# The node front carried inside two edge stages, and the scatter of source rows moved

**Profile.** How to read it: one execution, slowest core, us unless ns; L and a number is a source line. 1 busy time by engine, 2 the same in 40 slices (tenths; PEclk the granted TensorE clock), 3 DMA queues, 4 the chain that set the end, 5 groups by cost and what they waited for, 6 DMA issues and landing times. The chain is left out here.

```text
span 5103.4 us, 69687 instructions
## 1 busy us (share of the span) xinstructions
PE 3725.8 (73%) x13248; PEld 2134.2 (42%) x13248; DVE 3049.8 (60%) x10071; ACT 2553.4 (50%) x4685; POOL 1624.9 (32%) x1614
## 2 busy tenths in 40 slices
PE   6776399966443344433989998979998979997762
PEld 1122188844333322332544554434444434444652
DVE  6998488856533456654444445864555874335874
ACT  0133177734444466333654444645554644666873
POOL 0377400046477701776700001420000420002437
PEclk8798699977766666676999999989999999997555
DMA  0333234434433343333975556857556865446873
GB/s 26 98 112 104 40 116 125 127 88 108 103 98 105 101 125 110 80 87 86 276 219 180 183 181 205 266 178 221 203 203 206 274 193 182 153 154 197 271 230 112
DMA packets 692749, 781.54 MB, mean 153 GB/s; under 512 B 174614, under 2 KB 396534, under 8 KB 692516
## 3 DMA queue, kind: packets, MB, share of 16 engines
q1 hardware_dynamic: 635814, 677.34, 43.5%
q0 software_dynamic: 49600, 89.68, 6.3%
q10 hardware_dynamic: 7200, 13.11, 0.7%
HBM read 475.86 MB, written 307.38 MB: 153 GB/s over the span
## 5 line engine op out<-in xcount | busy, mean ns | idle before, releaser
L816 POOL DMA_INDIRECT gs_hs<-scratch_hr,gs_ix x200 | 210.7, 1054 | 1396.4 <-DMA gs_ix<-scratch_index 1350.6
L2438 DVE COPY pbn_z<-pbn_p 128x512 f32<-128x512 f32 (+1 forms) x294 | 202.8, 690 | 591.0 <-PE pbn_p L2407 590.8
L2407 PE MATMUL pbn_p<-pbn_y,l_w 128*128 128x512 f32 x1176 | 550.9, 591 | 0.0
L2358 ACT ACTIVATE pbn_y<-pbn_p,norm 128x512 f32<-128x512 f32 (+1 forms) x588 | 423.2, 769 | 180.9 <-PE pbn_p L2398 180.8
L2058 PE MATMUL gs_p<-gs_h,l_w1e 128*128 128x512 f32 (+1 forms) x784 | 363.1, 606 | 54.9 <-ACT gs_h L2070 29.9
L2398 PE MATMUL pbn_p<-pbn_h,l_w1e 128*128 128x512 f32 (+1 forms) x784 | 370.7, 596 | 19.8 <-ACT pbn_h L2343 19.8
L2407 PEld LDWEIGHTS pbn_p<-pbn_y,l_w 128*128 128x128 f32 x1176 | 223.1, 190 | 279.0 <-issue 270.7
L2544 POOL TENSOR_TENSOR rn_x<-rn_x,bias_rows 128x512 f32<-128x512 f32 x98 | 124.3, 1268 | 641.0 <-DMA rn_x<-scratch_x 640.9
L2100 DVE BATCH_NORM_STATS2 node_stats<-gs_p 128x512 f32 (+1 forms) x392 | 247.5, 683 | 105.3 <-PE gs_p L2058 105.3
L611 POOL DMA_INDIRECT rk_bi<-scratch_bounds,rk_ki x200 | 196.6, 983 | 248.2 <-DMA rk_ki<-scratch_keys_i 187.6
L816 POOL DMA_INDIRECT e_xs<-in_x,e_ix x100 | 103.6, 1036 | 537.4 <-DMA e_keep<-scratch_keep_d 481.4
(11 more groups left out here) (435 smaller groups left out, 9391.0 us busy)
## 6 DMA issues: line engine op xcount, KB each, us to landing
scratch_zb<-pbn_z SPq DMA_DIRECT2D x194, 256.0 KB
scratch_hr<-pbn_r SPq DMA_DIRECT2D x194, 256.0 KB, 2.4
scratch_x<-e_xo SPq DMA_DIRECT2D x100, 256.0 KB
df_x<-in_x SPq DMA_DIRECT2D x97, 256.0 KB, 2.9
scratch_x<-df_x SPq DMA_DIRECT2D x97, 256.0 KB
pbn_x<-scratch_x SPq DMA_DIRECT2D x97, 256.0 KB, 2.7
gs_zn<-scratch_zb SPq DMA_DIRECT2D x97, 256.0 KB, 5.7
pbn_z<-scratch_zb SPq DMA_DIRECT2D x97, 256.0 KB, 2.8
```

Of the source, the lines that this page charges most:

```text
L816: pool.indirect_dma_start(out=out[:, g, :], out_offset=None, in_=table, in_offset=bass.IndirectOffsetOnAxis(ap=ix[:, g * NIX + k:g * NIX + ...
L2358: act.activation(y[:, s, k, 0:n], p1[s % 2][k][:, 0:n], ACT.Relu, scale=norm1[:, 0, k:k + 1], bias=norm1[:, 1, k:k + 1]).then_inc(own_a, o ...
L2407: last = pe.matmul(p2[s % 2][:, 0:n], env.w2[:, i, k, :], y[:, s, k, 0:n], start=k == 0, stop=k == 1)
L2438: v.tensor_copy(z2[:, s, 0:n], p2[s % 2][:, 0:n]).then_inc(written, 1)
```

**Old kernel.**

| | before |
|---|---|
| median of 3 runs | 5114.1 us (5107.3 to 5115.45) |
| profiled execution | 5105.06 us, span 5103.4 us |
| TensorE busy / mean granted clock | 3725.8 us (73%) / 0.828 |
| VectorE busy | 3049.8 us (60%) |
| ScalarE busy | 2553.4 us (50%) |
| GpSimd busy | 1624.9 us (32%) |

**Task.**

```
x1  = layernorm(x  + L0(x));   L0: agg = segment_sum(edge_weight*x[src], dst); relu((x+agg) @ W1 + b1) @ W2 + b2
x2  = layernorm(x1 + L1(x1));  L1: f = ssp(edge_attr @ We1 + be1) @ We2 + be2; msg = (x1 @ Wn)[dst] * f
                                   agg = segment_sum(msg, src); x1 + ssp(agg @ W2 + b2) @ W3 + b3
x3  = layernorm(x2 + L2(x2));  L2: msg = concat(x2[dst], x2[src]-x2[dst]) @ W.T + b; segment_max(msg, dst), 0 if none
out = layernorm(x3 + L3(x3));  L3: h = x3 @ W_atom + b_atom; three times:
                                   z = (1+eps)*h + segment_sum(relu(h[src]+ea), dst)
                                   h = relu(bn(relu(bn(z @ W1 + b1)) @ W2 + b2)); at the end h @ W_out + b_out
```

**Patch.**

`dense_front` goes. `edge_layer1` also runs the front's chunks 0 to 49 and `edge_layer2` its chunks 50 to 97, two chunks per edge group, woven by `blend`; there a step marked `True` is one of the edge group's and runs in every second step. The front's own code is unchanged but has one PSUM bank for its product (`two=False`) in place of two, and the edge stages give up one bank each. `edge_layer2` stores the rows of the sources as a second dense block of x3 and no longer scatters them; `first_states` gathers from that block, keeps all gathered rows in SBUF, and the first column pass over the slots scatters them on GpSimd. The Gram matrix takes each source once by a factor (`once`), at the cost of four more activations per group.

```diff
+def blend(st, nodes, every, *stages):
+
+
+
+
+    span = every * NS
+    most = max(lag for lag, *_ in stages)
+
+    def group(k):
+        for h in range(span):
+            for lag, fn, *edges in stages:
+                at = h - lag
+                if edges and at % every == 0:
+                    chunk, turn, slot, limit = NS * k + at // every, k + at // span, at // every % NS, CH
+                elif not edges:
+                    chunk, turn, slot, limit = span * k + at, every * k + at // NS, at % NS, nodes
+                else:
+                    continue
+                if not isinstance(k, int) or 0 <= chunk < limit:
+                    fn(chunk, turn, slot)
+    even, last = -(-most // span), min((nodes - 1) // span, (CH - 1) // NS)
+    for k in range(even):
+        group(k)
...
-def edge_layer1(nc, env, D):
+def edge_layer1(nc, env, A, D, base, nodes):
+        nf = Front(nc, env, A, D, Mem(nc, ctx, "f1"), base, nodes, False)
...
-        td, te, pe1, pf, px = (m.ps(n) for n in ("td", "te", "pe1", "pf", "px"))
-        (filled, ranks_in, got, stored, sent, turned, copied_x, copied_e, hidden, softened, filtered, projected, multiplied,
+        tde, pe1, pf, px = (m.ps(n) for n in ("tde", "pe1", "pf", "px"))
...
-                pipeline(Steps(sp, own), CH, NS, (6, store), (0, load), (1, load_ranks))
+                nf.begin_loads(sp)
+                blend(Steps(sp, own), nodes, 2, (0, nf.load(sp)), (12, store, True), (0, load, True),
+                      (2, load_ranks, True), (7, nf.store(sp)))
+                nf.end_stores(sp)
...
-                pipeline(Steps(pool, own), CH, NS, (0, gather), (3, send), (0, gather_src))
+                blend(Steps(pool, own), nodes, 2, (0, gather, True), (6, send, True), (0, gather_src, True))
...
-                pipeline(st, CH, NS, (3, finish), (2, product), (1, filt), (0, copy))
+                nf.begin_vector(v)
+                blend(st, nodes, 2, (3, nf.invert(v)), (3, nf.mix(v)), (2, copy, True), (4, nf.invert2(v)),
+                      (4, nf.mask(v)), (4, filt, True), (4, nf.offset(v)), (3, nf.sample2(v)), (6, finish, True),
+                      (5, product, True), (3, nf.weigh2(v)), (2, nf.sample(v)), (2, nf.weigh1(v)))
...
-                pipeline(st, CH, NS, (3, root), (1, soft), (0, copy))
+                blend(st, nodes, 2, (3, nf.root(act)), (1, copy, True), (1, nf.relu(act)), (4, nf.root2(act)),
+                      (6, root, True), (0, nf.copy(act)), (3, soft, True), (5, nf.norm(act)))
...
-                pipeline(Steps(pe, own), CH, NS, (2, project), (1, hide), (0, turn))
+                pe.wait_ge(nf.one_col, 1)
+                blend(Steps(pe, own), nodes, 2, (1, nf.hide(pe)), (0, nf.turn(pe)), (2, hide, True), (6, nf.gram(pe)),
+                      (4, project, True), (0, turn, True), (1, turn_edges, True), (2, nf.project(pe)))
...
-def edge_layer2(nc, env, D):
+def edge_layer2(nc, env, A, D, base, nodes):
+        nf = Front(nc, env, A, D, Mem(nc, ctx, "f2"), base, nodes, False)
...
+        xu, once = m.sb("xu", NS, G, F), m.sb("once", NS, G)
-        ta, tb, pm, tr = m.ps("ta"), m.ps("tb"), m.ps("pm"), [m.ps("tr0"), m.ps("tr1")]
+        ta, tb, pm, tr = m.ps("ta"), m.ps("tb"), m.ps("pm"), m.ps("tr")
...
+                    sp.dma_start(rows4(D["x3"], c, N + EP), xu[:, s, :, :]).then_inc(stored[s], 16)
...
-                def send(c, j, s):
-                    pool.wait_ge(normed, c + 1)
-                    pool.wait_ge(rows_in[s], 16 * (j + 1))
-                    pool.sem_inc(own, 1)
-                    for g in range(G):
-                        k = g * NIX + IX_OUT_S
-                        pool.indirect_dma_start(
-                            out=D["x3"], out_offset=bass.IndirectOffsetOnAxis(ap=ixs[:, s, k:k + 1], axis=0),
-                            in_=xg[:, s, g, 0:F], in_offset=None, bounds_check=N - 1, oob_is_err=False)\
-                            .then_inc(sent[s], 16)
-                pipeline(Steps(pool, own), CH, NS, (0, gather), (6, send))
-                for s in range(NS):
-                    pool.wait_ge(sent[s], 16 * G * uses(s))
+                blend(Steps(pool, own), nodes, 2, (0, gather, True))
...
+                blend(st, nodes, 2, (3, nf.invert(v)), (3, nf.mix(v)), (2, scan, True), (3, subtract, True),
+                      (4, nf.invert2(v)), (3, select, True), (4, nf.mask(v)), (0, differ, True), (4, nf.offset(v)),
+                      (3, nf.sample2(v)), (4, measure, True), (5, scale, True), (3, nf.weigh2(v)), (2, nf.sample(v)),
+                      (2, nf.weigh1(v)))
...
-                        act.wait_ge(stored[s], 16 * j)
-                        act.wait_ge(sent[s], 16 * G * j)
+                        act.wait_ge(stored[s], 32 * j)
                         act.wait_ge(grammed, c + 1 - NS)
                     norm_rows(act, vv[:, s, 0:G], sd[:, s, 0:G], off[:, s, 0:G], xo[:, s])
-                    norm_rows(act, vv[:, s, G:2 * G], sd[:, s, G:2 * G], off[:, s, G:2 * G], xg[:, s, :, 0:F])\
-                        .then_inc(normed, 1)
+                    norm_rows(act, vv[:, s, G:2 * G], sd[:, s, G:2 * G], off[:, s, G:2 * G], xu[:, s])\
+                        .then_inc(own_a, one(st))
+                    act.wait_ge(own_a, steps(st))
+                    for g in range(G):
+                        last = act.activation(xg[:, s, g, 0:F], xu[:, s, g, :], ACT.Copy, scale=once[:, s, g:g + 1])
+                    last.then_inc(normed, 1)
...
+                blend(st, nodes, 2, (3, nf.root(act)), (1, copy, True), (5, root, True), (1, nf.relu(act)),
+                      (2, bias, True), (4, nf.root2(act)), (0, nf.copy(act)), (6, apply, True), (5, nf.norm(act)))
...
+                blend(Steps(pe, own), nodes, 2, (1, nf.hide(pe)), (0, nf.turn(pe)), (3, back, True), (7, gram, True),
+                      (6, nf.gram(pe)), (0, turn, True), (1, mix, True), (2, nf.project(pe)))
...
+                    gather4(pool, xs[:, c, :, :], D["x3"], ix[:, c, :], IX_SRC_X, got[c % NS])
...
+            if slots and i == 0:
+                @block.gpsimd
+                def _(pool):
+                    for c in range(CH):
+                        for g in range(G):
+                            k = g * NIX + IX_OUT_S
+                            pool.indirect_dma_start(
+                                out=D["x3"], out_offset=bass.IndirectOffsetOnAxis(ap=env.ix[:, c, k:k + 1], axis=0),
+                                in_=env.xs[:, c, g, :], in_offset=None, bounds_check=N - 1, oob_is_err=False)\
+                                .then_inc(sent[c % NS], 16)
+                    for s in range(NS):
+                        pool.wait_ge(sent[s], 16 * G * uses(s))
...
-            dense_front(nc, env, A, D)
             edge_layer0(nc, env, A, D)
-            edge_layer1(nc, env, D)
+            edge_layer1(nc, env, A, D, 0, 2 * CH)
             keep_rows(nc, env, D)
             source_layer1(nc, env, D)
-            edge_layer2(nc, env, D)
+            edge_layer2(nc, env, A, D, 2 * CH, DC - 2 * CH)
```

More of the change, by code:

```diff
@@ L135, in weave, with unrolled @@
     for k in range(last, (max(chunks - 1, (CH - 1) * NS) + most) // span + 1):
+        group(k)
+def unrolled(chunks, slots, *stages):
+    for h in range(chunks + max(lag for lag, _ in stages)):
+        for lag, fn in stages:
+            if 0 <= h - lag < chunks:
+                fn(h - lag, (h - lag) // slots, (h - lag) % slots)
+def blend(st, nodes, every, *stages):
[15 more added lines that the diff above has]
+    for k in range(even):
+        group(k)
+    begun = st.base + st.n
+    group(even)
+    per = st.base + st.n - begun
+    with st.eng.Fori(even + 1, last) as k:
+        st.base, st.n = begun + (k - even) * per, 0
+        group(k)
+    st.base, st.n = begun + (last - even) * per, 0
+    for k in range(last, (max(nodes - 1, (CH - 1) * every) + most) // span + 1):
         group(k)
@@ L377 @@
 ROW = F + 12
-NIX = 9
-(IX_SRC, IX_DST, IX_SRC_D, IX_DST_D, IX_SRC_S, IX_DST_S, IX_OUT_D, IX_OUT_S, IX_SRC_R) = range(NIX)
+NIX = 10
+(IX_SRC, IX_DST, IX_SRC_D, IX_DST_D, IX_SRC_S, IX_DST_S, IX_OUT_D, IX_OUT_S, IX_SRC_R, IX_SRC_X) = range(NIX)
 NFL = 4
@@ L711, in _ @@
                 pick(IX_SRC_R, td[:, :], slotn[:, :], srcc[:, :], 0)
+                pick(IX_SRC_X, td[:, :], slotn[:, :], slot[:, :], N + EP)
                 put(IX_DST_D, d_vd)
@@ L1097, in copy @@
                 def copy(c, j, s):
-                    v.wait_ge(turned, c + 1)
-                    v.tensor_copy(et[:, s, :], te[:, :]).then_inc(copied_e, 1)
+                    v.wait_ge(turned_e, c + 1)
+                    v.tensor_copy(et[:, s, :], tde[:, :]).then_inc(copied_e, 1)
                 def filt(c, j, s):
@@ L1148, in copy @@
                     act.wait_ge(turned, c + 1)
-                    act.activation(xt[:, s, :], td[:, :], ACT.Copy).then_inc(copied_x, 1)
+                    act.activation(xt[:, s, :], tde[:, :], ACT.Copy).then_inc(copied_x, 1)
```

(74 more changed lines are left out.)

7 lines of the change are left out of this document (4 added, 3 removed).

**Predicted.** The fullest engine queue plus hand-overs was to bound each woven stage: GpSimd, 17 us a group, then VectorE, 17.5. 5114 - 442 + 50 + 57 + 17 + 4 = 4800, put at 4815 us for imperfect interleaving, range 4745 to 4910.

**Effect.** Run time went up by 2.3%.

| | before | after |
|---|---|---|
| median | 5114.77 us (4 runs) | 5232.34 us (5229.2 to 5235.57, 4 runs) |
| ratio | | 1.0228, interval 1.0207 to 1.0248 |
| span of the profiled execution | 5103.4 us | 5227.3 us |
| node front as a stage | 442 us | none; `edge_layer1` starts 433 us earlier |
| `edge_layer1` | 400 us | 618 us |

The kernel became slower by 118 us. The stages add up to it: -433 + 218 + 285 + 18 + 32 = +120 us, of 124 us between the two spans. Everything behind the first slot pass starts 120 us later (the first load of the following pass at 2826.4 in place of 2706.4 us).

A forecast was written before the change was run, and what follows sets the result against it.

The forecast's parts named there:

- the step that failed: Both woven edge stages: the largest per-engine sum of busy time sets a group, 15.4 us of GpSimd, then 15.6 of VectorE.
- a little for hand-overs: Woven edge stages: allowance above the largest busy sum, 17 us a group for 15.4, and 17.5 for 15.6.
- the ends of the stages: Filling and draining of the woven stages: 25 us in the first, 35 us in the second.
- 442 us were booked: Node front as a stage of its own: the change removes its 442 us outright.
- The rival that the prediction named: Woven edge stages: no overlap, they give back all 442 us, scatter adds 17, 5131 us; slower by over 0.2%: chance 0.03.
- The single PSUM bank: First woven stage: one buffer for the front's product in place of two, a reason for 17 us a group.
- 17 us were forecast for the first slot pass: First slot pass, 116 us before: the moved scatter's 100 issues need 128 us and a few to land, plus 17.
- 4 for the slot stage: First slot stage: the wider index and its single index load, plus 4 us.

**Why the prediction was wrong.**

It forecast 4815 us (4745 to 4910), and the kernel took 5232 us against 5115 before, a ratio of 1.0228.

**The main cause.** The weaving put the front's product at the end of TensorE's step, behind all edge work, and VectorE's sample of it (its layer-norm statistics) at the end of VectorE's, while ScalarE's root of the sample and VectorE's mix, which uses that root, open the next step. So between two roots there was a round trip: mix and, behind it, an edge copy on VectorE, then TensorE's edge steps and behind them the product, then the sample, then the next root. In one group of the first woven stage this took 12.2 us, and each of the three engines stood idle in turn. The other half of that group took 10.3 us, with ScalarE busy nearly without a gap. With TensorE's product alone moved ahead of the edge steps, nothing else touched, the kernel took 5027.8 us, 205 us less, 1.6% faster than before the change.

**What bounds the stages: the step that failed.** The prediction added the busy times per engine, 15.4 us of GpSimd, 13.6 of ScalarE, 13.3 of VectorE, 14.4 of TensorE, and took 17 us a group for the largest of them and a little for hand-overs; in the second stage 15.6 us of VectorE and 17.5. The sums held: per group the first stage shows 13.4 us of ScalarE, 14.0 of VectorE and 14.7 of TensorE busy (335.5, 349.9 and 368.7 us over 25), the second 16.0 of VectorE. The groups took 23.0 and 25.5 us. Taking the largest sum of busy time as the bound was the step that failed; in the first woven stage one half of a group was bound by the round trip through three in-order queues and the other by ScalarE's queue alone, with every engine at or below 60% over the stage. Over 25 and 24 groups the two misses are 150 and 192 us of the 417 us by which the forecast fell short; the ends of the stages make up the rest of their 618 and 683 us against 450 and 455 forecast. Of the 417 us the better order of TensorE's queue takes back 205; that kernel is still 213 us above the forecast.

**What the removal of the front gives.** 442 us were booked, and the stages behind it started 433 us earlier. The two woven stages gave back 218 + 285 = 503 us.

**The rival that the prediction named.** No overlap at all, 4.5 us a chunk and 5131 us, was given 3 chances in 100. That is nearly what came in the first stage (8.2 us for two chunks, 9.0 alone). The second was worse than no overlap: 11.3 us more than before, and 13.4 more than the same stage without its scatters took alone. The rival deserved far more: the lags in the diff show, without a time, that the product stands last in TensorE's step and root and mix first in the next.

**The single PSUM bank** was named as a reason for 17 in place of 15.4 us. With a second bank for the front and the order as it was, the kernel took 5226.7 us: no effect. With TensorE's product moved ahead, the second bank brought 5012.7 against 5027.8 us, with overlapping intervals. The Trainium skill, "Perfetto Trace Analysis", section "Matmuls", advises that independent matmul groups rotate through different PSUM banks so that one is read while the next is computed. In this case that was worth some 15 us if anything, and only with the better order. In both runs the edge work gave a further bank up for it, with all waits kept. That the edge work shares banks at all was not tested by a run; in 400 us of the first woven stage TensorE waited 2.4 us, and its weight load 6.3 us, for the copy that frees the shared transpose bank.

**The softplus.** ScalarE's block of 5.2 us looked like the other half of the ring. With exponential and logarithm left out, 5.1 us less of ScalarE's work a group, the stage gained 1.2 us a group (31 us in all, 5201.3 us), as VectorE's queue in that half is nearly as long.

**The scatter.** 17 us were forecast for the first slot pass and 4 for the slot stage; they grew by 32 and 18. The 128 us of issues were right (127.6), but the pass has some 10 us ahead of the first issue and 10 behind the last, which the forecast set against a pass of 116 us that already held them. Why the slot stage grew by 18 us stays open. On the other side, without its four scatters per group and without the front, the second edge stage took 340 in place of 398 us. With the scatter moved and the front left alone the kernel took 5107.3 us, ratio 1.0002, so this half of the change is neutral.

**What stays open.** With TensorE's product moved ahead a group still takes 20.5 and 20.0 us, 3.5 and 2.5 more than assumed. VectorE's edge steps moved ahead of root and mix, with TensorE's queue left alone, gave 5153.5 us, 79 less, all of it in the second stage. The second woven stage was read from its waits, not step by step. Both orders together, or the sample moved ahead in VectorE's queue, were not tried; that the rest is the same ring is read from the waits and not shown by a run.

The Trainium skill, "Perfetto Trace Analysis", section "Optimization Strategy", says that a kernel whose regimes load different engines may gain from interleaving them. The runs bear out the "may": the same interleaving gave 5232 us in one order of TensorE's queue and 5028 us in another. "PSUM — Partial Sum Buffer", section "Engine vs sequencer instructions", also of the Trainium skill, has the queues of ScalarE and VectorE as strictly first in, first out. The trace agrees: the edge copy, whose input TensorE had finished before its 7.6 us of idle time, started at 1304.44 us, behind the mix at 1303.39 us and the root it waits for.

**What to carry to other kernels.**

Before two loops are woven into one set of in-order queues, write down for each engine where in its step the other loop's work stands, and follow one item through all queues: the period is at least that round trip, whatever the busy sums say. A product that another engine waits for goes ahead of the filler work in its queue, not behind it. Where the steps alternate between kinds of work, add the slowest path of each kind (here 12.2 + 10.3 us) and not the mean over both. When all engines show 50 to 60% busy in a stage, try the order first: here it was worth 205 us, where a second bank for the product was worth 6 and 15 us, with overlapping intervals, and cheaper instructions on ScalarE 31.

**What the runs showed of the hardware.**

TensorE's granted clock fell in its idle stretches, and the work right behind them was slow. In one group of the first woven stage TensorE was idle for 7.55 us up to 1305.17 us. The granted clock (the third number from the end) was 0.50 at the end of the idle time and in the first work behind it, the level of 1.2 GHz, and 1.00, that of 2.4 GHz, from 1308.8 us on:

```profile
1303.00:1305.00 2.00, 0.00 (x0) 0.00 (x0) 1.78 (x6) 2.00 (x7) 1.59 (x2) 0.50 0.77 218
1305.20:1307.20 2.00, 2.00 (x3) 0.97 (x4) 1.69 (x9) 1.01 (x3) 1.47 (x2) 0.50 0.95 278
1308.80:1310.60 1.80, 1.80 (x17) 1.64 (x15) 0.33 (x4) 0.00 (x0) 0.64 (x1) 1.00 0.82 238
```

The edge product behind the idle time, two of 128x512, took 2.07 us, where a pair of that shape of the front took 1.02 us in the busy part of the same group; the Gram step behind it took 1.81 us, and 1.06 later in the group. Both stand in the 12.2 us half, ahead of the front's product, so the lower clock adds about 1.8 us to that round trip, an estimate from these four rows; no run tells it apart. The mean granted clock of the woven stages was 0.79 and 0.78, against 0.96 in the front alone and 0.66 in the edge stages alone. With TensorE's product moved ahead the first woven stage had 0.81, and TensorE was busy for 351.0 us in place of 368.7.

The scatter's issues cost in the slot pass what they had cost in the edge stage: 0.97 us busy each, 100 in 127.6 us.
